# Storing the neighbour axis ahead of the node axis in a graph-convolution kernel

## The chip, the cores and the metric

The kernel runs on one core of one Trainium2 chip. The metric is the device time of one execution in microseconds (us); the figure quoted is the median of several runs. Five engines work side by side and meet at semaphores: PE (TensorE, the matrix multiplier; its weight loads are listed as PEld), DVE (VectorE), ACT (ScalarE), POOL (GpSimd) and SP (SyncE, which starts the DMAs here). On-chip data lie in SBUF; PE writes its results to PSUM, from which ACT or DVE take them.

## The reference

The input is 16 images of 96 channels, 64 by 64 pixels, all float32. Two layers follow each other.

```python
# layer 0: graph convolution over windows of 8 x 8 pixels (64 nodes)
y = affine(conv1x1(x, fc1_w, fc1_b), fc1_s, fc1_t)
nodes = ...                                # (window, 64 nodes, 96)
idx = knn_idx(nodes, 9)                    # the 9 nearest nodes, the node itself among them
x_j = jax.vmap(lambda n, i: n[i])(nodes, idx)
feat = jnp.concatenate([x_i, x_j - x_i], axis=-1)
h = jnp.einsum('bnkc,oc->bnko', feat, ew) + eb      # 192 outputs for each node and neighbour
h = jax.nn.gelu(h * es + et, approximate=False)
h = jnp.max(h, axis=2)                     # over the 9 neighbours
x = affine(conv1x1(window_reverse(h), fc2_w, fc2_b), fc2_s, fc2_t) + x
# layer 1: inverted bottleneck
h = relu(bn(conv1x1(x, w1)))               # 96 -> 576 channels
h = relu(bn(depthwise3x3(h, wd)))
x = x + bn(conv1x1(h, w2))                 # 576 -> 96
```

## The kernel before

**Units of work.** An image has 64 windows, taken two at a time: 32 pairs an image, 512 in all (`PAIRS`, `NPAIRS`). One pass of the loop body is a slot, and in slot P every engine works on pieces of several pairs at once. A strip is 16 image rows of layer 1; it takes eight slots of its own (`SLOTS`), and there are 64 strips. Each engine's program is written out by hand in the function `image` of its block, in a fixed order, and engines wait for each other only through semaphores.

**One pair.** PE computes the scores of pair P + 3 (`scores`). DVE takes the eight largest, their indices, and a small feature from the indices (`largest`, `indices`, `feature_a`). ACT squares it (`feature_square`), PE transposes it and multiplies it with a constant (`feature_transpose`, `expand`), so that the PSUM tile `pone` holds, for each of the KN = 8 neighbours k and each of the 64 nodes n, a value from which a relu makes a one-hot column. That relu is `onehot` on ACT: it writes the one-hot matrix into `MV`, 64 partitions by 512 columns for each window. PE multiplies `VU` (the node values already multiplied with the layer's weights) by `MV` (`gather`, three parts of 512 columns) and the ninth neighbour, the node itself, by an identity kept in the last 64 columns of `MV` (`gather_self`, 192 columns). ACT applies gelu to the three parts (`gelu`) and to the self part (`gelu_self`) and writes all into one tile `g` of 3 x 64 x 9 = 1728 values per partition. DVE takes the maximum over the nine (`maxima`) into `hid`.

**The two orders.** In `pone` the neighbour axis k is the slow one and the node axis n the fast one. In `MV`, and so in `pg` and `g`, n is the slow one and k the fast one. ACT changes the order in `onehot`: it reads `pone` at steps of 64 elements and writes `MV` contiguously. `gelu` writes `g` in runs of eight values with one left free; `gelu_self` fills that one, so it writes single values nine elements apart. `maxima` reads `g` contiguously.

**Other work in the same slots.** The list `misc_jobs` puts the 1x1 convolutions, the norms and the two wide convolutions of layer 1 into PE and ACT between the steps of a pair; the depthwise convolution is 40 `tap` instructions a strip on DVE, of which four to six stand in each slot (`TAP_COUNTS`), and the first tap of each channel group is on ACT (`tap0`). On DVE a slot is: two taps, `largest`, perhaps `normalise`, a tap, `indices`, a tap, `feature_a`, `maxima` of pair P - 1, the other taps. PE's scores of pair P wait for the indices of the pair before (`idx_ready`).

Of the kernel before, what the change touches and what calls it, by code (L numbers as in the profile page):

```python
# [4 lines left out]
B, C, H, W = 16, 96, 64, 64  # L5
WS = 8
NODES = WS * WS
O = 2 * C
KN = 8
# [11 lines left out]
ONE128 = 128  # L21
# [129 lines left out]
def due(count):  # L151

    return not isinstance(count, int) or count > 0


def build(nc, x, p97, p128, rows97, consts, consts128, consts16, out):
    f32, f16, u32 = mybir.dt.float32, mybir.dt.float16, mybir.dt.uint32
    ALU, ACT, AX = mybir.AluOpType, mybir.ActivationFunctionType, mybir.AxisListType
    ctx = ExitStack()
    with ctx:  # L160
        def sb(name, shape, dt=f32):
            return ctx.enter_context(nc.sbuf_tensor(name, shape, dt))

        def pb(name, shape):
            return ctx.enter_context(nc.psum_tensor(name, shape, f32))

        def sem(name):
            return ctx.enter_context(nc.semaphore(name))
# [19 lines left out]
        def col97(k):  # L188
# [13 lines left out]
        eye = cst[:, 81:81 + NODES]  # L202
# [20 lines left out]
        feat = sb("feat", [128, 2, 128], f16)  # L223
        featT = sb("featT", [128, 2, NODES], f16)
        VU = sb("VU", [128, 2, 2, O])
        MV = sb("MV", [128, 2, 2, (KN + 1) * NODES])
        g = sb("g", [128, 2, 3, NODES, KN + 1])
        gflat = g[:, 0].rearrange("p c n k -> p (c n k)")
        c16f = gflat[:, 0:C16]
        r97 = g[0:C + 1, 1].rearrange("p c n k -> p (c n k)")[:, 0:3 * O]  # L230
        hid = sb("hid", [128, 2, PPC, 3, NODES])
        x1 = sb("x1", [C, H, W])
        hpad = sb("hpad", [128, 5, STRIP + 2, PADW])
# [5 lines left out]
        pself = pb("pself", [128, 512])  # L239
        pone = pb("pone", [128, KN, NODES])  # L240
        pvu = pb("pvu", [128, 512])
        pg = [pb(f"pg{k}", [128, 512]) for k in range(2)]
# [19 lines left out]
        hid_ready, tap0_done, tap_done, relu_done = (sem(n) for n in (  # L262
            "hid_ready", "tap0_done", "tap_done", "relu_done"))
# [118 lines left out]
        def _(pe):  # L382
# [145 lines left out]
            def gather(P, p, part):  # L528
                n = 3 * P + part

                if due(count := n - 1):
                    pe.wait_ge(gelu_done, count)
                ps = pg[(3 * p + part) % 2]
                r = p % 2
                cols = [MV[:, r, w, 0:KN * NODES] for w in range(2)]
                if part < 2:
                    last = nc.tensor.matmul(ps[:, :], VU[:, r, part, 0:ONE128], cols[part], start=True, stop=True)  # L537
                else:
                    for w in range(2):
                        last = nc.tensor.matmul(ps[64 * w:64 * w + 64, :], VU[:, r, w, ONE128:O], cols[w],  # L540
                                                start=True, stop=True)
                last.then_inc(gather_ready, 1)

            def gather_self(P, p):
                r = p % 2

                pe.wait_ge(featT_evac, P + 3 if not isinstance(P, int) else min(P + 3, NPAIRS))
                for w in range(2):
                    nc.tensor.matmul(pself[:, 64 * w:64 * w + 64], VU[:, r, w, 0:ONE128], MV[:, r, w, KN * NODES:],  # L549
                                     start=True, stop=True)  # L550
                for w in range(2):
                    last = nc.tensor.matmul(pself[64 * w:64 * w + 64, 128:192], VU[:, r, w, ONE128:O],  # L552
                                            MV[:, r, w, KN * NODES:], start=True, stop=True)
                last.then_inc(self_ready, 1)

            pe.wait_ge(consts_ready, 1)
# [1 line left out]
            def image(b, p0, p1):  # L558
                for p in range(p0, p1):
# [7 lines left out]
                    if valid(P, NPAIRS):  # L567
                        if due(count := P + 1):
                            pe.wait_ge(onehot_ready, count)
                        if due(count := P + 1):  # L570
                            pe.wait_ge(vu_evac, count)
                        gather(P, p, 0)
# [6 lines left out]
                    if valid(P, NPAIRS):  # L579
                        gather(P, p, 1)  # L580
# [4 lines left out]
                    if valid(P, NPAIRS):  # L585
                        gather(P, p, 2)
                    for k in part_of(jobs, 2):
                        shared_job(b, p, k, jobs[k])
                    if valid(P, NPAIRS):
                        gather_self(P, p)  # L590
# [7 lines left out]
        def _(act):  # L598
# [100 lines left out]
            def onehot(P, p):  # L699
                act.wait_ge(onehot_in, P + 1)  # L700

                if due(count := P - 1):
                    act.wait_ge(self_ready, count)
                for w in range(2):
                    h = 64 * w
                    last = nc.scalar.activation(MV[h:h + 64, p % 2, w, 0:KN * NODES].rearrange("p (n k) -> p n k", k=KN),  # L706
                                                pone[h:h + 64, :, :].rearrange("p k n -> p n k"), ACT.Relu,
                                                bias=nbias[h:h + 64, :], scale=1.0)
                last.then_inc(onehot_ready, 1)

# [6 lines left out]
            def gelu(P, p, part):  # L717
                act.wait_ge(gather_ready, 3 * P + part + 1)
                if part == 0:

                    if due(count := P - 1):
                        act.wait_ge(hid_ready, count)
                nc.scalar.activation(g[:, p % 2, part, :, 0:KN],  # L723
                                     pg[(3 * p + part) % 2][:, :].rearrange("p (n k) -> p n k", k=KN),
                                     ACT.Gelu).then_inc(gelu_done, 1)

            def gelu_self(P, p):
                act.wait_ge(self_ready, P + 1)
                nc.scalar.activation(g[:, p % 2, :, :, KN],  # L729
                                     pself[:, 0:192].rearrange("p (c n) -> p c n", c=3),  # L730
                                     ACT.Gelu).then_inc(self_gelu, 1)

# [31 lines left out]
            def image(b, p0, p1):  # L764
                for p in range(p0, p1):
# [7 lines left out]
                    if valid(P, NPAIRS):  # L773
                        gelu(P, p, 0)
# [5 lines left out]
                    if valid(P + 1, NPAIRS):  # L780
                        onehot(P + 1, p + 1)
                    if valid(P + 2, NPAIRS):
                        featT_copy(P + 2, p + 2)
                    if valid(P, NPAIRS):
                        gelu(P, p, 1)
# [6 lines left out]
                    if valid(P, NPAIRS):  # L792
                        gelu(P, p, 2)
# [4 lines left out]
                    if valid(P, NPAIRS):  # L798
                        gelu_self(P, p)
# [5 lines left out]
                    for _, t, s, groups in due_in(RELU2_AT, b, p):  # L805
                        for gr in groups:
                            relu2(s, t % 2, gr)
# [5 lines left out]
        def _(dve):  # L813
            steps = [0]

            def step(ins):

                steps[0] += 1
                ins.then_inc(dve_setup, 1)
                dve.wait_ge(dve_setup, steps[0])  # L820
# [25 lines left out]
            for r in range(2):  # L846
                for w in range(2):
                    v, u = 64 * w, 64 * (1 - w)
                    nc.vector.tensor_copy(MV[v:v + 64, r, w, KN * NODES:], eye[v:v + 64, :])
                    nc.vector.tensor_copy(MV[u:u + 64, r, w, KN * NODES:], eye[u:u + 64, :])  # L850
                    step(nc.vector.tensor_copy(MV[u:u + 64, r, w, 0:KN * NODES].rearrange("p (n k) -> p n k", k=KN),
                                               eye[u:u + 64, :].unsqueeze(2).to_broadcast([64, NODES, KN])))

            es = r97[:, 0:O]
            step(nc.vector.tensor_tensor(wVU[:, 1, :], r97[:, O:2 * O], r97[:, 2 * O:3 * O], ALU.subtract))
# [58 lines left out]
            def maxima(P, p):  # L914
                c, j, r = (p % PAIRS) // PPC, p % PPC, p % 2
                if due(count := P + 1):
                    dve.wait_ge(self_gelu, count)
                nc.vector.tensor_reduce(hid[:, c % 2, j, :, :], g[:, r], op=ALU.max, axis=AX.X).then_inc(hid_ready, 1)  # L918

            def tap(s, sp_, gr, k):  # L920

# [122 lines left out]
```

## Time and profile before

| what | value |
|---|---|
| median of 3 runs | 4728.44 us (4724.27 to 4728.72) |
| the profiled execution | 4724.27 us, its span 4722.5 us |
| granted PE clock | 0.993 of full speed over the span |
| PE busy | 4573.2 us, 97% |
| DVE busy | 4099.6 us, 87% |
| ACT busy | 3835.1 us, 81% |
| POOL busy | 290.9 us, 6% |
| DMA | 83.58 MB, mean 18 GB/s |

The span runs from the first instruction to the last one; the execution's own time is 1.8 us longer. A share of busy time is an average over the whole span; matmuls overlap and their ends are modelled, so 97% does not mean that PE streams columns 97% of the time.

### The profile page before, as it was taken

What the parts mean: (1) busy time and instruction counts of PE and PEld (TensorE: products, weight loads), DVE (VectorE), ACT (ScalarE), POOL (GpSimd) and SP (SyncE); (2) the same over time, 40 slices, a digit from 0 to 9 for tenths busy, and PEclk for the clock granted to TensorE, in tenths of its full rate; (3) what the DMA queues carried; (4) which work ended last, traced back from release to release, by engine and by line L of the source; (5) the groups of instructions that cost most, each with busy time, mean ns of one, the idle gap of its engine ahead of it and who ended that gap; (6) DMA issues with size and microseconds to landing.
All of it is one profiled execution on the core that took longest, in us unless ns stands there. A gap on an engine that the chain in (4) does not pass through costs nothing.

```text
span 4722.5 us, 87472 instructions
## 1 busy us (share of the span) xinstructions
PE 4573.2 (97%) x28416; PEld 2568.5 (54%) x28416; DVE 4099.6 (87%) x5297; ACT 3835.1 (81%) x7749; POOL 290.9 (6%) x260
## 2 busy tenths in 40 slices
PE   5999999999999999999999999999999999999996
PEld 3555555555555555555555555555555555555553
DVE  3698888989888989888988899888899898888998
ACT  4888888888888878878888888888888888788884
POOL 0000000000000000000000000000000000000000
PEclk9999999999999999999999999999999999999997
DMA  1000000000000000010000000000000000100000
GB/s 43 16 16 20 11 27 13 18 20 18 18 14 25 11 22 18 11 28 10 20 20 11 27 11 19 21 18 18 14 25 11 22 18 11 27 11 13 13 8 12
DMA packets 33519, 83.58 MB, mean 18 GB/s; under 512 B 4674, under 2 KB 4930, under 8 KB 29956
## 3 DMA queue, kind: packets, MB, share of 16 engines
q1 hardware_dynamic: 33028, 77.38, 5.9%
q8 instruction: 265, 4.34, 0.4%
q14 instruction: 226, 1.85, 0.1%
HBM read 52.20 MB, written 25.17 MB: 16 GB/s over the span
## 4 chain that ended last, share of the span: by engine, by line
PE 86%; ACT 7%; DVE 4%; issue 3%; SPq 0%; DMA 0%; ACTq 0%; POOL 0%; DVEq 0%; POOLq 0%
PE pg L537 20%; PE pmisc L442 10%; PE pmisc L458 9%; PE pg L540 8%; PE pvu L524 7%; PE pself L549 4%; DVE acc L931 3%; PE pmisc L466 3%; PE pmisc L461 3%; PE pmisc L411 3%; PE pmisc L420 2%; PE pself L552 2%; PE pone L510 2%; PE pmisc L396 2%; PE pmisc L426 2%
## 5 line engine op out<-in xcount | busy, mean ns | idle before, releaser
L931 DVE SCALAR_TENSOR_TENSOR acc<-hpad,w,acc 128x1024 f32<-128x1024 f32 (+1 forms) x2560 | 2924.7, 1176 | 272.1 <-ACT acc L739 250.4
L537 PE MATMUL pg<-MV,VU 128*128 128x512 f32 x2048 | 1143.4, 640 | 44.7 <-ACT VU L714 40.5
L918 DVE TENSOR_REDUCE hid<-g 128x192 f32<-128x1728 f32 x512 | 996.2, 1946 | 0.9 <-ACT g L729 0.8
L723 ACT ACTIVATE g<-pg 128x512 f32<-128x512 f32 x1536 | 915.1, 596 | 94.9 <-PE pg L537 55.1
L706 ACT ACTIVATE MV<-pone,cst 64x512 f32<-64x512 f32 x1024 | 695.8, 680 | 9.6 <-PE pone L510 0.3
L442 PE MATMUL pmisc<-x,w 96*128 96x384 f32 (+1 forms) x1536 | 644.3, 501 | 11.6 <-ACT hpad L653 10.8
L653 ACT ACTIVATE hpad<-pmisc,sh,sc 128x384 f32<-128x384 f32 (+1 forms) x768 | 507.3, 661 | 49.3 <-PE pmisc L442 22.3
L458 PE MATMUL pmisc<-acc,w 128*96 128x256 f32 x2048 | 509.9, 392 | 26.2 <-ACT acc L746 22.4
L540 PE MATMUL pg<-MV,VU 128*64 128x512 f32 x2048 | 529.3, 593 | 0.5 <-ACT g L723 0.5
L442 PEld LDWEIGHTS pmisc<-x,w 96*128 96x128 f32 x1536 | 268.2, 191 | 414.8 <-issue 303.6
L458 PEld LDWEIGHTS pmisc<-acc,w 128*96 128x96 f32 x2048 | 317.0, 164 | 290.6 <-issue 169.3
L684 ACT ACTIVATE res<-pmisc,sc 96x256 f32<-96x256 f32 x256 | 119.9, 469 | 409.3 <-PE pmisc L466 409.3
L524 PE MATMUL pvu<-wVU,y 97*64 97x192 f32 x4096 | 445.9, 338 | 0.0
L524 PEld LDWEIGHTS pvu<-wVU,y 97*64 97x64 f32 x4096 | 256.8, 136 | 323.3 <-issue 291.3
L746 ACT ACTIVATE acc<-acc,shd,scd 128x1024 f32<-128x1024 f32 (+1 forms) x320 | 360.0, 1149 | 15.8 <-DVE acc L931 15.4
L549 PEld LDWEIGHTS pself<-MV,VU 128*128 128x128 f32 x2048 | 308.1, 191 | 117.8 <-issue 36.2
L882 DVE MAX8 top<-pscore 128x8 f32<-128x64 f32 x512 | 117.1, 229 | 280.7 <-PE pscore L489 276.4
L537 PEld LDWEIGHTS pg<-MV,VU 128*128 128x128 f32 x2048 | 307.9, 190 | 84.4 <-issue 55.0
L739 ACT ACTIVATE acc<-hpad,w 128x1024 f32<-128x1024 f32 (+1 forms) x320 | 335.1, 1048 | 0.0
L729 ACT ACTIVATE g<-pself 128x192 f32<-128x192 f32 x512 | 264.9, 517 | 32.8 <-PE pself L552 31.1
L549 PE MATMUL pself<-MV,VU 128*128 128x64 f32 x2048 | 286.5, 262 | 0.5 <-ACT featT L692 0.3
L367 POOL COPY xs<-xn 96x512 f32<-96x512 f32 x128 | 159.5, 1246 | 1972.7 <-DVE xn L912 1972.7
(98 smaller groups left out, 4883.8 us busy)
## 6 DMA issues: line engine op xcount, KB each, us to landing
xin<-in_x_dram SPq DMA_DIRECT2D x32, 768.0 KB, 5.7
xres<-in_x_dram SPq DMA_DIRECT2D x128, 192.0 KB, 2.5
out_dram<-res SPq DMA_DIRECT2D x128, 192.0 KB, 2.1
g<-in_consts_dram SPq DMA_DIRECT2D x1, 640.0 KB
w<-in_p_dram SPq DMA_DIRECT2D x1, 570.5 KB
w<-in_p_dram SPq DMA_DIRECT2D x1, 259.2 KB
g<-in_rows_dram SPq DMA_DIRECT2D x1, 218.2 KB
cst<-in_consts_dram SPq DMA_DIRECT2D x1, 72.5 KB
```

The source lines that it names most:

```text
L442: last = nc.tensor.matmul(ps[:, o:o + (hi - lo) * W], w1T[:, gr * 128:(gr + 1) * 128], x1[:, lo:hi, :], start=True, stop=True)
L458: nc.tensor.matmul(ps[0:C, 0:4 * W], w2T[:, gr, :], acc[:, par, gr, q * 4 * W:(q + 1) * 4 * W], start=(gr == 0), stop=False)
L524: last = nc.tensor.matmul(pvu[h:h + 64, O * w:O * (w + 1)], nodes, wVU[:, k, :], start=True, stop=True)
L537: last = nc.tensor.matmul(ps[:, :], VU[:, r, part, 0:ONE128], cols[part], start=True, stop=True)
L540: last = nc.tensor.matmul(ps[64 * w:64 * w + 64, :], VU[:, r, w, ONE128:O], cols[w], start=True, stop=True)
L549: nc.tensor.matmul(pself[:, 64 * w:64 * w + 64], VU[:, r, w, 0:ONE128], MV[:, r, w, KN * NODES:], start=True, stop=True)
L653: nc.scalar.activation(hpad[:, gr, r0:r1, 1:W + 1], ps[:, o:o + (r1 - r0) * W].rearrange("p (row col) -> p row col", col=W), ACT.Relu, bia ...
L706: last = nc.scalar.activation(MV[h:h + 64, p % 2, w, 0:KN * NODES].rearrange("p (n k) -> p n k", k=KN), pone[h:h + 64, :, :].rearrange("p ...
L723: nc.scalar.activation(g[:, p % 2, part, :, 0:KN], pg[(3 * p + part) % 2][:, :].rearrange("p (n k) -> p n k", k=KN), ACT.Gelu).then_inc(ge ...
L746: nc.scalar.activation(acc[:, par, gr, 0:n], acc[:, par, gr, 0:n], ACT.Relu, bias=shd[:, gr:gr + 1], scale=scd[:, gr:gr + 1]).then_inc(rel ...
L918: nc.vector.tensor_reduce(hid[:, c % 2, j, :, :], g[:, r], op=ALU.max, axis=AX.X).then_inc(hid_ready, 1)
L931: nc.vector.scalar_tensor_tensor(out=dst, in0=src, scalar=wk, in1=dst, op0=ALU.mult, op1=ALU.add).then_inc(tap_done, 1)
```

## The change

The axes n and k change places in `MV`, `pg` and `g`. `onehot` now reads `pone` and writes `MV` in the order in which `pone` lies. `gelu` writes 512 consecutive values. `gelu_self` writes three runs of 64 consecutive values. `maxima` reduces over k through a rearranged view, so that it reads `g` at steps of 64 elements (256 bytes), nine reads for each of the 192 results. The identity columns of `MV` are set by 8 copies instead of 12.

```diff
-        MV = sb("MV", [128, 2, 2, (KN + 1) * NODES])
-        g = sb("g", [128, 2, 3, NODES, KN + 1])
+        MV = sb("MV", [128, 2, 2, KN + 1, NODES])
+        g = sb("g", [128, 2, 3, KN + 1, NODES])
...
-                cols = [MV[:, r, w, 0:KN * NODES] for w in range(2)]
+                cols = [MV[:, r, w, 0:KN, :].rearrange("p k n -> p (k n)") for w in range(2)]
...
-                    last = nc.scalar.activation(MV[h:h + 64, p % 2, w, 0:KN * NODES].rearrange("p (n k) -> p n k", k=KN),
-                                                pone[h:h + 64, :, :].rearrange("p k n -> p n k"), ACT.Relu,
+                    last = nc.scalar.activation(MV[h:h + 64, p % 2, w, 0:KN, :], pone[h:h + 64, :, :], ACT.Relu,
                                                 bias=nbias[h:h + 64, :], scale=1.0)
...
-                nc.scalar.activation(g[:, p % 2, part, :, 0:KN],
-                                     pg[(3 * p + part) % 2][:, :].rearrange("p (n k) -> p n k", k=KN),
+                nc.scalar.activation(g[:, p % 2, part, 0:KN, :],
+                                     pg[(3 * p + part) % 2][:, :].rearrange("p (k n) -> p k n", k=KN),
                                      ACT.Gelu).then_inc(gelu_done, 1)
...
-                nc.scalar.activation(g[:, p % 2, :, :, KN],
+                nc.scalar.activation(g[:, p % 2, :, KN, :],
                                      pself[:, 0:192].rearrange("p (c n) -> p c n", c=3),
...
-                    nc.vector.tensor_copy(MV[v:v + 64, r, w, KN * NODES:], eye[v:v + 64, :])
-                    nc.vector.tensor_copy(MV[u:u + 64, r, w, KN * NODES:], eye[u:u + 64, :])
-                    step(nc.vector.tensor_copy(MV[u:u + 64, r, w, 0:KN * NODES].rearrange("p (n k) -> p n k", k=KN),
-                                               eye[u:u + 64, :].unsqueeze(2).to_broadcast([64, NODES, KN])))
+                    nc.vector.tensor_copy(MV[v:v + 64, r, w, KN, :], eye[v:v + 64, :])
+                    step(nc.vector.tensor_copy(MV[u:u + 64, r, w, :, :],
+                                               eye[u:u + 64, :].unsqueeze(1).to_broadcast([64, KN + 1, NODES])))
...
-                nc.vector.tensor_reduce(hid[:, c % 2, j, :, :], g[:, r], op=ALU.max, axis=AX.X).then_inc(hid_ready, 1)
+                nc.vector.tensor_reduce(hid[:, c % 2, j, :, :], g[:, r].rearrange("p c k n -> p c n k"),
+                                        op=ALU.max, axis=AX.X).then_inc(hid_ready, 1)
```

On ACT the instructions stand in the same order as before; what differs is the pattern of addresses. This is a piece of ACT's program in the first image, before the change (`g<-pg` is `gelu`, `g<-pself` is `gelu_self`, `MV<-pone` is `onehot`):

```order
L706 ACTIVATE MV<-pone,cst 64x512 x2
L692 ACTIVATE featT<-pself 128x64
L723 ACTIVATE g<-pg 128x64x8
L714 ACTIVATE VU<-pvu 128x384
L723 ACTIVATE g<-pg 128x64x8
L697 ACTIVATE feat<-feat 128x16
L729 ACTIVATE g<-pself 128x192
```

And this is the same piece after it:

```order
L706 ACTIVATE MV<-pone,cst 64x512 x2
L692 ACTIVATE featT<-pself 128x64
L722 ACTIVATE g<-pg 128x512
L713 ACTIVATE VU<-pvu 128x384
L722 ACTIVATE g<-pg 128x512
L697 ACTIVATE feat<-feat 128x16
L728 ACTIVATE g<-pself 128x3x64
```

Nothing moved. The output of `gelu` was 64 runs of 8 and is one run of 512; that of `gelu_self` was 192 separate values and is three runs of 64. Lines behind the edit have shifted by one or two.

On DVE the only instructions that come or go are the copies of the identity in the setup. Before, four groups of three:

```order
L844 CAST c<-g 128x1280
L849 COPY MV<-cst 64x64
L850 COPY MV<-cst 64x64
L851 COPY MV<-cst 64x512
L849 COPY MV<-cst 64x64
```

After, four groups of two:

```order
L843 CAST c<-g 128x1280
L848 COPY MV<-cst 64x64
L849 COPY MV<-cst 64x576
L848 COPY MV<-cst 64x64
```

One short copy of each group is gone and the long one is 64 columns longer. From there on DVE's order is the same, `maxima` included.

## Rows read from the trace of the kernel before

**Rows 1.** Waits of DVE in 2000 to 2283 us: waiter, awaited, total, times, longest
```profile
DVE acc L931 <- ACT acc L739: 16.4, 4, 4.1
DVE top L882 <- PE pscore L489: 13.7, 11, 4.2
DVE acc L931 <- issue: 1.9, 1, 1.9
```

**Rows 2.** Busy time of the engines in that window
```profile
core 0: us, PE busy (x) PEld busy (x) DVE busy (x) ACT busy (x) POOL busy (x), PEclk, DMA share, GB/s
2000.00:2283.00 283.00, 280.39 (x1754) 157.73 (x1753) 250.68 (x324) 235.04 (x474) 18.47 (x16) 1.00 0.06 18
```

**Rows 3.** Chain of waits, 2126 to 2153 us: start, us, what
```profile
2131.62 1.27 ACT diag L754 x4
2132.88 0.38 ACT VU L714
2133.26 0.23 issue
2133.50 1.12 PE pg L537 x2
2134.62 0.88 PE pmisc L411 x8
```

**Rows 4.** Busy time of the engines in that stretch, and in the one behind it
```profile
2126.30:2152.40 26.10, 24.10 (x168) 14.05 (x164) 24.49 (x31) 25.84 (x56) 2.83 (x2) 1.00 0.00 1
2152.40:2267.00 114.60, 114.60 (x707) 64.27 (x707) 102.70 (x134) 92.68 (x187) 6.40 (x6) 1.00 0.05 13
```

**Rows 5.** The reduction of `maxima` (line 918): duration ns min/median/max, first and last start
```profile
L918 DVE TENSOR_REDUCE hid<-g x512: 1936/1946/1968, 87.1 to 4606.9; 128x192 f32<-128x1728 f32 x171
```

**Rows 6.** Groups of instructions by line and shape: count, busy us, mean ns, idle before
```profile
L931 DVE SCALAR_TENSOR_TENSOR acc<-hpad,w,acc 128x1024 f32<-128x1024 f32 x2048 | 2588.8, 1284 | 272.1 <-ACT acc L739 250.4 <-issue 21.7
L931 DVE SCALAR_TENSOR_TENSOR acc<-hpad,w,acc 128x512 f32<-128x512 f32 x512 | 380.1, 742 | 0.0
```

**Rows 7.** The same view, ACT's instructions
```profile
L723 ACT ACTIVATE g<-pg 128x512 f32<-128x512 f32 x1536 | 915.1, 596 | 94.9 <-PE pg L537 55.1 <-PE pg L540 22.7 <-issue 13.3
L706 ACT ACTIVATE MV<-pone,cst 64x512 f32<-64x512 f32 x1024 | 695.8, 680 | 9.6 <-PE pone L510 0.3
L653 ACT ACTIVATE hpad<-pmisc,sh,sc 128x384 f32<-128x384 f32 x640 | 429.1, 671 | 49.3 <-PE pmisc L442 22.3 <-DVE acc L931 10.6
L739 ACT ACTIVATE acc<-hpad,w 128x1024 f32<-128x1024 f32 x256 | 289.3, 1130 | 0.0
L729 ACT ACTIVATE g<-pself 128x192 f32<-128x192 f32 x512 | 264.9, 517 | 32.8 <-PE pself L552 31.1
L692 ACT ACTIVATE featT<-pself 128x64 f16<-128x64 f32 x512 | 114.3, 223 | 12.7 <-PE pself L500 0.3
L636 ACT ACTIVATE x<-pmisc,l0sc 96x512 f32<-96x512 f32 x128 | 87.4, 683 | 124.5 <-PE pmisc L426 124.5
L631 ACT ACTIVATE invb<-pmisc 97x512 f32<-97x512 f32 x128 | 77.4, 605 | 17.6 <-PE pmisc L411 17.0
```

**Rows 8.** The same view, setup copies and writes with a step
```profile
L851 DVE COPY MV<-cst 64x512 f32<-64x512 f32 x4 | 1.7, 416 | 0.0
L850 DVE COPY MV<-cst 64x64 f32<-64x64 f32 x4 | 0.8, 189 | 0.1
L835 DVE MEMSET feat<- 128x128 uint32 x1 | 0.2, 165 | 0.0
L832 DVE MEMSET hpad<- 128x90 f32 x1 | 0.1, 133 | 0.3 <-DVE l0sc L829 0.3
L834 DVE MEMSET zrow<- 128x64 f32 x1 | 0.1, 112 | 0.0
```

**Rows 9.** POOL's first step of the norms (line 348): duration, first and last start
```profile
L348 POOL TENSOR_SCALAR clamped<-ssq x32: 247/288/297, 53.5 to 4387.7; 128x16 f32<-128x16 f32 x32
```

More of the change, by code:

```diff
@@ L225, in build @@
         VU = sb("VU", [128, 2, 2, O])
-        MV = sb("MV", [128, 2, 2, (KN + 1) * NODES])
-        g = sb("g", [128, 2, 3, NODES, KN + 1])
-        gflat = g[:, 0].rearrange("p c n k -> p (c n k)")
+        MV = sb("MV", [128, 2, 2, KN + 1, NODES])
+        g = sb("g", [128, 2, 3, KN + 1, NODES])
+        gflat = g[:, 0].rearrange("p c k n -> p (c k n)")
         c16f = gflat[:, 0:C16]
-        r97 = g[0:C + 1, 1].rearrange("p c n k -> p (c n k)")[:, 0:3 * O]
+        r97 = g[0:C + 1, 1].rearrange("p c k n -> p (c k n)")[:, 0:3 * O]
         hid = sb("hid", [128, 2, PPC, 3, NODES])
@@ L548, in gather_self @@
                 for w in range(2):
-                    nc.tensor.matmul(pself[:, 64 * w:64 * w + 64], VU[:, r, w, 0:ONE128], MV[:, r, w, KN * NODES:],
+                    nc.tensor.matmul(pself[:, 64 * w:64 * w + 64], VU[:, r, w, 0:ONE128], MV[:, r, w, KN, :],
                                      start=True, stop=True)
@@ L552, in gather_self @@
                     last = nc.tensor.matmul(pself[64 * w:64 * w + 64, 128:192], VU[:, r, w, ONE128:O],
-                                            MV[:, r, w, KN * NODES:], start=True, stop=True)
+                                            MV[:, r, w, KN, :], start=True, stop=True)
                 last.then_inc(self_ready, 1)
```

## The prediction

> **What bounds the kernel now.** I read the table of busy shares first: PE 97%, DVE 87%, ACT 81%. That ranks the engines but does not say who would notice a change of DVE or ACT. So I took a stretch of 283 us from the middle, about one image, and read the engines' busy time in it. PE is busy 280.39 us, DVE 250.68 us, ACT 235.04 us [rows 2]. The waits of DVE in the same stretch say where its other 32 us are: 16.4 us in front of a tap that needs the first tap from ACT, 13.7 us in front of the score maximum that needs PE, 1.9 us for its own earlier tap [rows 1]. So DVE is not the bound, but its room is small. The reduction starts 512 times, from 87.1 to 4606.9 us [rows 5], so a pair takes 4519.8 / 511 = 8.845 us. DVE is busy 250.68 / 283 of that, 7.835 us, and idle 1.01 us. This 1.01 us is the number against which every cost on DVE is held.
>
> The chain of waits runs through PE for most of the span. In one stretch, 2126 to 2152 us, it runs through ACT: the diagonals, the copy of `VU`, then the gather that waits for it [rows 3]. In those 26.10 us ACT is busy for 25.84, PE for 24.10. In the 114.6 us behind it PE is busy without a gap and ACT for 92.68 [rows 4]. The stretch belongs to the norms of a half image, which come 32 times [rows 9]. ACT's speed can pay there and hardly anywhere else.
>
> **The change, part by part.**
>
> *PE.* The gather reads the same 512 consecutive columns of `MV`, only filled in another order. No address, no count and no wait of PE changes: nothing.
>
> *`onehot` on ACT, 1024 instructions.* It loses the reading at steps of 64 elements. It takes 680 ns for 512 elements with a bias tile; the instruction of line 636, also 512 elements from PSUM with one bias tile but read in runs of eight, takes 683 ns [rows 7]. The long step in PSUM costs ACT nothing now, so nothing is saved. The Trainium skill, Advanced Engine Details and Errata, section PSUM Cachelines, wants every two consecutive elements to be contiguous for best throughput; it says so of matmuls. If that held for ACT's reads, this edit would be a gain. The trace speaks against it with the two durations just given.
>
> *`gelu` on ACT, 1536 instructions.* Before, it writes runs of eight. Two plain copies from PSUM give the contiguous rate: 605 ns for 512 elements and 223 ns for 64 [rows 7], so (605 - 223) / 448 = 0.853 ns an element and 223 - 64 x 0.853 = 168 ns fixed. `gelu` has 596 ns for 512, below that line's 605. Nothing to save.
>
> *`gelu_self` on ACT, 512 instructions.* By the same line 192 elements should take 168 + 192 x 0.853 = 332 ns. They take 517 ns [rows 7], which is (517 - 168) / 192 = 1.82 ns an element. What sets it apart is that every element goes 36 bytes from the last. After the change it writes runs of 64, so I expect 330 ns, 0.185 us saved a pair, 95 us of ACT's busy time in all. Where PE sets the pace that is hidden by PE. In an ACT-bound stretch there are three of them in 26 us, so 32 x 3 x 0.185 = 18 us could leave the span, if DVE does not take over.
>
> *`maxima` on DVE, 512 instructions.* This is the edit that decides. It takes 1946 ns for 1728 contiguous elements with a spread of 32 ns [rows 5]. After it, every element is 256 bytes from the last. No instruction of DVE in this trace reads SBUF so. The nearest rows on both sides are these. Lower end, no cost: `onehot`'s reads from PSUM at this very step are free, and DVE's memset of 90 separate elements takes 133 ns, on the line between the contiguous 64 elements (112 ns) and 128 elements (165 ns) [rows 8]. Upper end: `gelu_self`'s writes. It is the only instruction here with many single-element steps in SBUF, and it pays. DVE's contiguous rate is (1284 - 742) / 512 = 1.059 ns an element from the two sizes of the tap [rows 6]. Taken as a rate of the memory, 1.82 ns an element, the step adds 1728 x (1.82 - 1.059) = 1315 ns. Taken as a factor, 1.82 / 0.853 = 2.13 on DVE's rate, it adds 1728 x 1.059 x 1.13 = 2068 ns. So the cost is between 0 and 2.07 us a pair. The free rows are a read of PSUM and a very short write; the dear one is a long access of SBUF, as this is. I take the rate, 1.31 us, and expect a reduction of 3.26 us.
>
> The Trainium skill, Vector Engine (DVE) Microarchitecture Reference, section Measured stream behaviour on trn2, has DVE at full rate only while consecutive elements come in runs of at least two adjacent words, and gives 1.73 to 1.76 ns an element for a source that hops on every element. By 1.75 the estimate would be 1.19 us a pair instead of 1.31. No run here shows it yet; the 1.82 of `gelu_self` on ACT agrees with it. The same section speaks against it too: a one-source instruction whose read stream alternated between two regions ran at the full rate, and sources stepping by 24 words took 2.50 ns. I come back to both with the rivals.
>
> *The sum.* DVE's work a pair becomes 7.835 + 1.315 = 9.15 us, over today's period of 8.845. DVE becomes the bound. If its idle time vanished, the period would grow by 0.305 us, 511 x 0.305 = 156 us. Not all of it will. Behind the reduction stand, on DVE, the next slot's taps, the score maximum and the indices; PE's next scores wait for these indices, and ACT's write of `hpad` for the last taps of a group. I looked at whether the two waits of rows 1 survive. ACT's tap of group 1 comes after a write of `hpad` that needs the last tap of group 2; with DVE late there are the reduction (3.26) and three taps (1.28, 0.74, 1.28 [rows 6]), 6.6 us, between that tap and the one that needs ACT, and ACT has two writes of `hpad` (0.67 each), `gelu_self` (0.33) and the tap itself (1.13) to do, 2.8 us [rows 7]. PE gets the indices more than half a slot before DVE wants the scores. Both should nearly vanish; I leave an eighth of the 1.01 us, 0.12 us a pair, 61 us. The sum is 156 + 61 = 217 us. ACT's 18 us are hidden, since DVE is the bound there too (it is busy 24.49 of the 26.10 us already [rows 4]).
>
> *Setup on DVE.* Four copies of 189 ns go and four of 416 ns get an eighth longer [rows 8]: between 0.8 us less and, if the longer copies lost half their rate, 1.0 us more. I take nothing.
>
> Span 4722.5 + 217 = 4939.5, time 4941 us against the profiled execution's 4724.27. The median of the runs shown lies 4.2 us above that execution, well inside the uncertainty, so I forecast 4940. The case's own range comes from its two soft numbers: with 1.2 us and no idle left it is 4722.5 + 511 x 0.19 = 4820; with 1.31 us and 0.4 us of idle left it is 4722.5 + 511 x 0.705 = 5083.
>
> **The rivals.**
>
> *A, the forecast: the reduction takes about 3.2 us, DVE becomes the bound.* 4940 us. For it: the one long stepped access in SBUF pays 0.97 ns an element. Against it: a write on another engine stands in for a read.
>
> *B, the step is free for DVE's reads.* Then only ACT changes. The 18 us of the ACT-bound stretches come off: 4722.5 - 18 + 1.8 = 4706 us, 0.38% faster; with half of it, 4715. For it: the reads of `onehot` and the stepped memset. Against it: `gelu_self`. The skill's alternating read stream at the full rate would lead here.
>
> *C, the step costs a factor or more.* With 2.07 us DVE's pair is 9.90 us, the period grows by 1.06, 542 us, and with half the idle remainder of A it is 4722.5 + 542 + 30 = about 5295 us. By the skill's 2.50 ns for 24-word steps the added cost would be an estimated 2.5 us a pair and the time about 5510 us. The point from which DVE decides is an added 1.01 us a pair, or 1.64 ns an element; C lies far beyond it.
>
> *D, the step costs less than the room.* A cost of 0.3 to 1.0 us a pair fits into DVE's idle time on average. In a stretch where DVE is busy 24.49 of 26.10 us it does not fit, and there a loss takes the place of ACT's gain: 32 stretches with three reductions of 0.7 us less 1.6 us of room give 16 us, about 4740 us.
>
> That `gelu_self` does not get faster, because its 517 ns come from something else than the step, changes A and C by nothing and makes B "no change" with 4724 us.
>
> **How the numbers follow.** A 0.50, B 0.28, C 0.15, D 0.07. The likeliest is A, 4940 us, with 4820 to 5083 as its own range. The range for all has to take in B, since 0.28 is more than may be left out: its low end is 4700. With A, D and nine tenths of B it holds 0.82 when it reaches 5180, and I leave C out. What a measurement of this kernel can tell from no change is about 0.2%, 9.5 us. Faster by more: seven tenths of B, 0.20. Within: the rest of B and a little of D, 0.10. Slower: A, C and most of D, 0.70.
>
> **What the profile of the changed kernel would show.** The mean of the `maxima` group: 3.26 us by A, 1.95 by B, 4.0 or more by C. `gelu_self` at 330 ns, `gelu` at 596 and `onehot` at 680 unchanged. By A DVE's busy time rises to about 4770 us and its share to 97%, its waits for `pscore` and for ACT's first taps nearly vanish, and the chain of waits runs through line 930 and the reduction; PE shows waits for the indices or for taps. I am wrong if the reduction has its old duration, or if it has the forecast one and the waits of DVE stay as long as they are, which would give some 5400 us.

## The result and the profile after

| | before | after |
|---|---|---|
| median | 4728.55 us (4724.27 to 4728.72, 4 runs) | 4836.96 us (4835.97 to 4840.45, 4 runs) |
| span of the profiled execution | 4722.5 us | 4837.1 us |
| DVE busy | 4099.6 us | 4693.2 us |
| ACT busy | 3835.1 us | 3791.8 us |
| POOL busy | 290.9 us | 486.5 us |

The ratio of after to before is 1.0233, 95% interval 1.0216 to 1.025: the changed kernel is 2.3% slower. The forecast was 4940 us, within a range from 4700 to 5180. The direction came out and so did the main mechanism of case A, a slower reduction that makes DVE the bound. The size did not: the span was to grow by 217 us and grew by 114.6 us, so the forecast was 1.9 times what was measured.

The edited instructions after the change, by line and shape, with count, busy us, mean ns, and the idle time ahead of them:

```profile
L916 DVE TENSOR_REDUCE hid<-g 128x192 f32<-128x1728 f32 x512 | 1609.4, 3143 | 0.5 <-ACT g L728 0.5
L706 ACT ACTIVATE MV<-pone,cst 64x512 f32<-64x512 f32 x1024 | 694.6, 678 | 9.6 <-PE pone L510 0.4
L728 ACT ACTIVATE g<-pself 128x192 f32<-128x192 f32 x512 | 166.8, 326 | 26.3 <-PE pself L552 24.5
L849 DVE COPY MV<-cst 64x576 f32<-64x576 f32 x4 | 3.0, 747 | 0.1
L930 DVE SCALAR_TENSOR_TENSOR acc<-hpad,w,acc 128x1024 f32<-128x1024 f32 x2048 | 2582.5, 1282 | 25.8 <-ACT acc L738 25.8
```

`maxima` went from 1946 to 3143 ns; `gelu_self` from 517 to 326 ns; `onehot` stayed at 680, now 678 [rows 5, 7]. The taps, which were not touched, kept their 1284, now 1282 ns [rows 6]: the stepped read costs its own instruction and leaves the taps alone. The longer setup copy takes 747 instead of 416 ns [rows 8].

The reduction's durations and starts, and the same 283 us of the middle as in [rows 2]:

```profile
L916 DVE TENSOR_REDUCE hid<-g x512: 3090/3146/3232, 86.3 to 4720.4; 128x192 f32<-128x1728 f32 x171
...
2000.00:2283.00 283.00, 275.61 (x1716) 153.36 (x1715) 282.00 (x318) 230.46 (x471) 27.26 (x14) 1.00 0.06 17
```

A pair now takes (4720.4 - 86.3) / 511 = 9.069 us, 0.224 more than before; 511 x 0.224 = 114.5 us, which is the whole growth of the span, 114.6 us. DVE is busy 282.00 of 283 us. Its waits in that window, which were three lines and 32 us [rows 1], are this:

```profile
DVE acc L930 <- ACT acc L738: 1.0, 2, 0.6
```

Others wait for it instead. The waits on DVE over the whole span (waiter, awaited, us, times, longest):

```profile
ACT feat L697 <- DVE feat L897: 218.5, 188, 2.5
ACT g L722 <- DVE hid L916: 150.9, 141, 2.1
PEld pscore L487 <- DVE idx L887: 31.3, 53, 2.2
ACT hpad L653 <- DVE acc L930: 14.9, 19, 4.4
PE pscore L487 <- DVE idx L887: 8.2, 8, 2.1
```

The two large ones are on ACT: `feature_square` waits for the small feature, and the first `gelu` of a pair waits until `maxima` has released its half of `g`. The second kind passes on to PE:

```profile
PEld pg L540 <- ACT g L722: 54.3, 51, 1.3
PE pg L540 <- ACT g L722: 36.0, 48, 1.0
```

The chain that ended last, by engine, hides this. Before the change it reads:

```profile
PE 86%; ACT 7%; DVE 4%; issue 3%; SPq 0%; DMA 0%; ACTq 0%; POOL 0%; DVEq 0%; POOLq 0%
```

After the change:

```profile
PE 55%; DVE 20%; issue 13%; ACT 10%; DVEq 0%; SPq 0%; DMA 0%; ACTq 0%; POOL 0%; POOLq 0%
```

An engine busy 282 of 283 us holds only 20% of that chain, because PE is still nearly as full and the chain stays on an engine as long as nothing holds that engine up. The share of the chain says where it passed, not which engine sets the pace.

### The profile page after: what moved, and what is told of

It is laid out like the page before. It is cut to its first block, busy times and chain, and to the rows that moved or that the text cites. A ratio compares the mean times of both kernels' runs of the same rounds, so it can differ in the third digit from the quotient of the medians.

```text
span 4837.1 us, 87468 instructions
## 1 busy us (share of the span) xinstructions
PE 4619.9 (96%) x28416; PEld 2567.8 (53%) x28416; DVE 4693.2 (97%) x5293; ACT 3791.8 (78%) x7749; POOL 486.5 (10%) x260
## 4 chain that ended last, share of the span: by engine, by line
PE 55%; DVE 20%; issue 13%; ACT 10%; DVEq 0%; SPq 0%; DMA 0%; ACTq 0%; POOL 0%; POOLq 0%
DVE acc L930 13%; PE pg L537 11%; PE pmisc L458 8%; DVE hid L916 6%; PE pg L540 6%; PE pmisc L442 5%; PE pvu L524 4%; PE pself L549 3%; PE pmisc L466 2%; PE pmisc L461 2%; ACT diag L753 2%; PE pself L552 2%; ACT MV L706 2%; PE pmisc L403 2%; ACT g L722 2%
## 5 line engine op out<-in xcount | busy, mean ns | idle before, releaser
L930 DVE SCALAR_TENSOR_TENSOR acc<-hpad,w,acc 128x1024 f32<-128x1024 f32 (+1 forms) x2560 | 2917.3, 1174 | 25.8 <-ACT acc L738 25.8
L916 DVE TENSOR_REDUCE hid<-g 128x192 f32<-128x1728 f32 x512 | 1609.4, 3143 | 0.5 <-ACT g L728 0.5
L348 POOL TENSOR_SCALAR clamped<-ssq 128x16 f32<-128x16 f32 x32 | 93.2, 2911 | 2132.7 <-ACT ssq L624 2132.7
L697 ACT ACTIVATE feat<-feat 128x16 f16<-128x16 f16 x512 | 109.8, 214 | 220.9 <-DVE feat L897 218.5
```

The lines of the kernel that those rows point to most:

```text
L916: nc.vector.tensor_reduce(hid[:, c % 2, j, :, :], g[:, r].rearrange("p c k n -> p c n k"), op=ALU.max, axis=AX.X).then_inc(hid_ready, 1)
L930: nc.vector.scalar_tensor_tensor(out=dst, in0=src, scalar=wk, in1=dst, op0=ALU.mult, op1=ALU.add).then_inc(tap_done, 1)
```

## The experiments

Twelve kernels ran, in three groups, each beside runs of the kernel before on the same chip (its medians were 4726.55, 4726.55 and 4725.91 us). Ratios are to these, with 95% intervals.

**Is it the stepped read alone, and what is ACT's gain worth?** The changed kernel, but `maxima` reads the same values in address order, so it takes the maximum over the wrong nine.

```diff
-  g[:, r].rearrange("p c k n -> p c n k"),
+  g[:, r].rearrange("p c k n -> p (c k n)").rearrange("p (c n k) -> p c n k", c=3, k=KN + 1),
```

> The changed kernel with one difference: maxima reads the same 1728 values of g in the order of their addresses instead of at steps of 256 bytes, so the maximum is taken over the wrong nine values. All of ACT's new access patterns stay. Theory (the stepped read alone is the loss, and gelu_self's gain is real but hidden): the reduction is back at 1946 ns, gelu_self at 326 ns, time 4700 to 4715 us, that is about 18 us below the kernel before. Rival (something else in the change costs too, for instance the order of columns in MV on PE or the new writes of ACT): the time stays above 4750 us although the reduction is back at 1946 ns. Second rival (gelu_self's 0.19 us are hidden everywhere): 4722 to 4728 us, no change against the kernel before.

Measured: 4722.17 us, ratio 0.9991 (0.9982 to 1.0).

```profile
L916 DVE TENSOR_REDUCE hid<-g 128x192 f32<-128x1728 f32 x512 | 995.1, 1944 | 0.5 <-ACT g L728 0.5
L728 ACT ACTIVATE g<-pself 128x192 f32<-128x192 f32 x512 | 170.1, 332 | 32.7 <-PE pself L552 30.9
```

The loss goes with the stepped read. ACT's gain is there, 517 to 332 ns, but it brings 4.4 us in the medians, not 18: the 4700 to 4715 us of the expectation were missed, and the range of its second rival was met. The interval runs from a gain of 0.18% to none.

**Is it DVE's time, or does the stepped read hurt others too?** The kernel before with an added contiguous reduction.

```diff
+  nc.vector.tensor_reduce(spare[:, :], g[:, r].rearrange("p c n k -> p (c n) k")[:, 0:120, :],
+                          op=ALU.max, axis=AX.X)
   nc.vector.tensor_reduce(hid[:, c % 2, j, :, :], g[:, r], op=ALU.max, axis=AX.X).then_inc(hid_ready, 1)
```

> The kernel before, with one more contiguous reduction of 1080 values of g into a tile that nobody reads, ahead of maxima of each pair: about 1.25 us of DVE work more per pair, 1.2 us after overlap, and no stepped read. Theory (the loss is DVE occupancy alone: 7.84 + 1.20 us over a period of 8.845): 4830 to 4850 us, as the changed kernel; ACT waits for the reduction as there, and POOL's small steps of the norms stretch as there. Rival (the stepped read also costs its neighbours something, by holding a memory port against POOL or ACT): clearly less than the changed kernel, 4780 to 4810 us, and POOL's steps stay short.

Measured: 4833.92 us, ratio 1.0228 (1.0214 to 1.0242).

```profile
L919 DVE TENSOR_REDUCE spare<-g 128x120 f32<-128x1080 f32 x512 | 648.5, 1267 | 0.9 <-ACT g L730 0.8
...
ACT g L724 <- DVE hid L921: 132.2, 113, 1.9
```

The added reduction is recorded with 1.27 us, but the reduction behind it starts 1.19 us after it (the median), and that is close to the 1.20 us that the stepped read adds. DVE's busy time in the 283 us of the middle is nearly that of the changed kernel, 282.13 against 282.00 us:

```profile
2000.00:2283.00 283.00, 276.15 (x1724) 154.11 (x1725) 282.13 (x349) 233.07 (x474) 16.73 (x14) 1.00 0.06 17
```

So without any stepped read the same extra time on DVE gives the same loss, within the two intervals, and the same new wait of ACT. The loss is occupancy of DVE. POOL is a side matter, and there the expectation was only half met: the 16-element step of line 348 took 285 ns on average before, with a median of 288 [rows 9], 1168 ns with this dose and 2911 ns in the changed kernel. DVE is equally full in the last two, so its fullness alone does not set this time; what else does was not tested. POOL has 0% of the chain of waits in all of them.

The same with 57 instead of 120 groups of nine, half the dose:

> The kernel before, with one more contiguous reduction of 513 values of g into a tile that nobody reads, ahead of maxima: about 0.6 us of DVE work more per pair, DVE 8.44 us busy of a period of 8.845. Theory (DVE has a room of 1.0 us a pair and costs nothing until it is used up): the time stays within 0.3% of the kernel before, 4722 to 4740 us. Rival (costs on DVE count from the first microsecond in the stretches where DVE is already busy all the time): half of the 1.2 us dose's loss, 4770 to 4790 us.

Measured: 4733.66 us, ratio 1.0016 (1.0007 to 1.0025), inside the range of the theory. Its added reduction is recorded with 678 ns, and the next one starts 0.60 us after it. DVE's waits over the whole span shrank:

```profile
DVE acc L934 <- ACT acc L740: 147.0, 59, 6.8
DVE top L883 <- PE pscore L490: 119.0, 49, 6.6
```

They were 250.4 and 276.4 us over the span before (the first is in [rows 6]). The first 0.6 us a pair cost 7 us, the next 0.6 us cost 100. So the room of 1.01 us could be used.

**What does a stepped read cost?** The rows of nodes in `g` were cut into blocks of RUN nodes, stored as [part, block, neighbour, STEP places], so that `maxima` reads at steps of STEP words (4 bytes each); the results are the reference's. The reading side is shown here. The writes of `gelu` and `gelu_self` change with it: they now come in runs of RUN values.

```diff
-  g = sb("g", [128, 2, 3, KN + 1, NODES])
+  g = sb("g", [128, 2, 3, NODES // RUN, KN + 1, STEP])
...
-  g[:, r].rearrange("p c k n -> p c n k"),
+  g[:, r, :, :, :, 0:RUN].rearrange("p c m k t -> p c m t k"),
```

At 8 bytes (RUN 2, STEP 2):

> The changed kernel with g stored as [part, 32 blocks of nodes, 9 neighbours, 2 nodes]: maxima reads at steps of 8 bytes instead of 256, gelu and gelu_self write runs of two. The output is the reference's. Theory by 16-byte lines (two hits on a line are enough; the Trainium skill, SBUF - State Buffer, on cachelines): the reduction takes 1946 ns, the time is 4700 to 4715 us, better than both kernels. Theory by adjacent pairs (full rate only for runs of two adjacent words; the Trainium skill, Vector Engine (DVE) Microarchitecture Reference, Measured stream behaviour on trn2): the reduction takes 3.1 us or more, for its reads are never adjacent, the time is 4830 us or more; ACT's writes of pairs are at the full rate in both, gelu_self near 330 ns and gelu near 596.

At 260 bytes (RUN 64, STEP 65):

> The changed kernel with each row of 64 nodes in g padded to 65: maxima reads at steps of 260 bytes instead of 256. The output is the reference's. Theory (a step of any large size costs the same 1.73 ns an element): reduction 3.14 us, time 4830 to 4845 us. Rival (the cost of the changed kernel comes from the power of two, consecutive reads falling on one bank): the reduction is nearer to 1.95 us, the time below 4760 us.

At 16 bytes (RUN 4, STEP 4):

> g stored as [part, 16 blocks, 9 neighbours, 4 nodes]: maxima reads at steps of 16 bytes, so that no two consecutive reads fall in one 16-byte line; at 8 bytes the reduction had its old 1944 ns. The output is the reference's. Theory (the line is 16 bytes): the reduction is slow from here on, 3.1 us or more, time 4830 us or more. Rival (the line is longer, or steps cost only beyond 32 bytes): 1.95 us and 4725 to 4735 us.

At 64 bytes (RUN 16, STEP 16):

> g stored as [part, 4 blocks, 9 neighbours, 16 nodes]: maxima reads at steps of 64 bytes. The output is the reference's. Theory (a step of any large size costs the same): reduction 3.1 to 3.25 us, time 4835 to 4875 us. Rival (small steps cost more than large ones; the Trainium skill, Vector Engine (DVE) Microarchitecture Reference, has 2.50 ns an element for steps of 24 words, an estimated 4.4 us for this reduction): 4 us or more and 5200 us or more.

At 32 bytes (RUN 8, STEP 8):

> g stored as [part, 8 blocks, 9 neighbours, 8 nodes]: maxima reads at steps of 32 bytes; so far the reduction takes 1944 ns at 8 bytes, more than 3 us at 16, 64, 256 and 260. The output is the reference's. If the cost is one of leaving the 16-byte line, and a little more for the shortest such steps, it lies between that of 16 and that of 64 bytes, 3.1 to 3.4 us. If the banks of the memory play a part it is outside, as 260 bytes came out slower than 256.

At 80 bytes (RUN 16, STEP 20):

> g stored as [part, 4 blocks, 9 neighbours, 20 places of which 16 are used]: maxima reads at steps of 80 bytes, not a power of two. The output is the reference's. If only leaving the line counts: 3.1 to 3.25 us for the reduction, as at 64 and 256 bytes. If steps off a power of two cost more, as 260 against 256 bytes hints: 3.25 us or more, and up to the estimated 4.4 us that the 2.50 ns of the Trainium skill's 24-word steps would give.

Four of the six reductions, each from its own kernel. 8 bytes:

```profile
L917 DVE TENSOR_REDUCE hid<-g 128x192 f32<-128x1728 f32 x512 | 995.4, 1944 | 0.7 <-ACT g L729 0.7
```

16 bytes:

```profile
L917 DVE TENSOR_REDUCE hid<-g 128x192 f32<-128x1728 f32 x512 | 1683.0, 3287 | 0.5 <-ACT g L729 0.5
```

80 bytes:

```profile
L917 DVE TENSOR_REDUCE hid<-g 128x192 f32<-128x1728 f32 x512 | 1745.1, 3408 | 0.5 <-ACT g L729 0.5
```

260 bytes:

```profile
L917 DVE TENSOR_REDUCE hid<-g 128x192 f32<-128x1728 f32 x512 | 1663.7, 3249 | 0.5 <-ACT g L729 0.5
```

All of them, with the added time over 1946 ns divided by 1728 elements. The ratio of each is to the kernel before as it ran beside it; the row of 256 bytes is the result from above.

| step of the read | reduction | added per element | time of the kernel | ratio |
|---|---|---|---|---|
| 4 bytes (before) | 1946 ns | 0 | 4726.55 us | 1 |
| 8 bytes | 1944 ns | 0 | 4734.21 us | 1.0017 (1.0008 to 1.0026) |
| 16 bytes | 3287 ns | 0.78 ns | 4895.95 us | 1.0362 (1.0347 to 1.0378) |
| 32 bytes | 3335 ns | 0.80 ns | 4893.77 us | 1.0354 (1.0335 to 1.0373) |
| 64 bytes | 3099 ns | 0.67 ns | 4828.88 us | 1.0221 (1.0206 to 1.0237) |
| 80 bytes | 3408 ns | 0.85 ns | 4940.47 us | 1.0453 (1.0434 to 1.0472) |
| 256 bytes (the change) | 3143 ns | 0.69 ns | 4836.96 us | 1.0233 (1.0216 to 1.025) |
| 260 bytes | 3249 ns | 0.75 ns | 4871.62 us | 1.0311 (1.0295 to 1.0327) |

The cliff lies between 8 and 16 bytes. Beyond it the recorded cost is 0.67 to 0.85 ns an element, not rising with the length of the step; what orders it inside this band stays open. Two of the differences need care. From the start of the reduction to the start of the tap behind it are 3206 ns at 16 bytes and 3204 ns at 32 (medians over 496 places, 1862 ns before): the longer record at 32 bytes is not longer work, and the two kernels' times differ by 2 us. And the number of dimensions of the view is not the cost: the trace lists the free 8-byte read as [9, 2, 96] and the slow ones as [9, 4, 48] to [9, 64, 3].

Of the expectations, that for 16 bytes was met in full. At 8 bytes the reduction of the 16-byte-line theory was met, its 4700 to 4715 us were not (4734.21). At 260 bytes neither the theory (3.14 us, 4830 to 4845 us) nor the rival was: the power of two is not the culprit, for 260 bytes cost more than 256, and steps of any large size do not cost the same either. At 64 bytes the reduction lies at the lower end of its range and the time 6 us below its own. At 32 bytes the reduction lies inside 3.1 to 3.4 us, though not between those of 16 and 64 bytes, as was also expected. At 80 bytes the case for steps off a power of two was met.

A line of 16 bytes on which two reads are enough fits all of this, but a plain limit on the step, 8 bytes or somewhat more and below 16, would too; a step of 12 bytes, which could tell them apart, was not run. That a source must come in runs of adjacent words, as the Trainium skill, Vector Engine (DVE) Microarchitecture Reference, section Measured stream behaviour on trn2, has it, did not hold at 8 bytes, where only one in 18 reads is adjacent to the one before and the rate is full. Its 1.73 to 1.76 ns for a hopping source agrees with the change: 1.059 + 0.69 = 1.75 ns. Its 2.50 ns for 24-word steps was met nowhere; the step of 96 bytes itself was not run, the nearest, 80 bytes, gave 1.059 + 0.85 = 1.91 ns.

The kernel at 8 bytes is 8 us slower than before although its reduction is not. Its `gelu` writes runs of two values, where 596 ns were expected:

```profile
L723 ACT ACTIVATE g<-pg 128x512 f32<-128x512 f32 x1536 | 994.9, 648 | 106.5 <-PE pg L538 75.6 <-PE pg L541 22.4 <-issue 6.4
```

That is 52 ns more for each of 1536 instructions. It is the short runs: at 16 bytes, with runs of four and as many dimensions, `gelu` took 594 ns. That the 8 us come from it is likely, but no run separates it.

**A version better than both?** With the columns of `MV` and `pg` in the order [block of two nodes, neighbour, node], the reads stay at 8 bytes and `gelu` gets runs of 16 words.

```diff
-  g = sb("g", [128, 2, 3, KN + 1, NODES])
+  g = sb("g", [128, 2, 3, M, KN + 1, RUN])
...
-  last = nc.scalar.activation(MV[h:h + 64, p % 2, w, 0:KN, :], pone[h:h + 64, :, :], ACT.Relu,
+  last = nc.scalar.activation(MV[h:h + 64, p % 2, w, 0:KN * NODES].rearrange("p (m k t) -> p m k t", k=KN, t=RUN),
+                              pone[h:h + 64, :, :].rearrange("p k (m t) -> p m k t", t=RUN), ACT.Relu,
...
```

> A try at a kernel better than both: the columns of MV and pg in the order [32 blocks, 8 neighbours, 2 nodes], g as [part, 32 blocks, 9 neighbours, 2 nodes]. maxima reads at steps of 8 bytes, which cost nothing; gelu writes runs of 16 words, gelu_self runs of two, onehot reads PSUM in runs of two. The output is the reference's. Expected: reduction 1944 ns, gelu 596 (648 when it wrote runs of two), gelu_self 350, time 4718 to 4724 us, 0.1% below the kernel before, as with ACT's gain alone. Rival: onehot gets slower by its three-dimensional pattern, by 50 ns each, and the gain is gone: 4727 to 4735 us.

Measured: 4725.25 us, ratio 0.9997 (0.9988 to 1.0006). Reduction 1944 ns, `gelu` 601, `gelu_self` 350, `onehot` 679: the instructions took what was expected, within 5 ns. The time is 1 us above the expected range and below the rival's; the kernel is no faster than before within what can be measured.

**Why does ACT's gain bring so little?** Two kernels add a copy of 128 elements to ACT in the kernel before, in one behind `gelu_self`, in the other ahead of the copy of `VU`. The added line is the same in both:

```diff
+  nc.scalar.activation(spare[:, :], eye128[:, :], ACT.Copy)
```

> The kernel before, with one more copy of 128 elements into a tile that nobody reads, 0.3 us of ACT, right behind gelu_self in every slot. Theory (in the stretches where ACT is busy almost all the time the chain leaves ACT behind the copy of VU and comes back two gathers later, so what stands behind that copy has slack): a small loss, 4728 to 4738 us. Rival (in those stretches every 0.3 us counts, three slots in 32 stretches: 28 us, as the forecast for gelu_self had it the other way round): 4750 us or more.

> The same copy of 0.3 us on ACT, right ahead of the copy of VU in every slot, that is on the piece of the chain that runs through ACT. Theory (position decides): at least 32 x 3 x 0.27 = 26 us lost, 4750 us or more, and clearly more than with the copy behind gelu_self. Rival (ACT's total decides, not the place): the same time as with the copy behind gelu_self.

Measured: 4743.12 us, ratio 1.0037 (1.0023 to 1.0051), and 4748.99 us, ratio 1.0045 (1.0031 to 1.0059). Neither time lies in a range that was given in microseconds. The place matters little: the intervals overlap, and the medians lie 6 us apart, where the theory of position asked for clearly more with the second. That these 6 us are nothing is not shown, for only one run of the first kernel, 4745.28 us, lies above the lowest of the second, 4744.94. But 17 and 23 us are lost by the copy where the shortened `gelu_self` won only 4. The start times explain most of the difference. ACT's timeline in an ACT-bound stretch of the kernel before (start, us):

```profile
2134.29 0.52 ACT L729 ACTIVATE g<-pself 128x192 f32<-128x192 f32 x1
2134.58 1.13 ACT L739 ACTIVATE acc<-hpad,w 128x1024 f32<-128x1024 f32 x1
2135.59 1.24 ACT L746 ACTIVATE acc<-acc,shd,scd 128x1024 f32<-128x1024 f32 x1
```

The same place in the kernel with the contiguous reduction and the faster `gelu_self`:

```profile
2134.52 0.33 ACT L728 ACTIVATE g<-pself 128x192 f32<-128x192 f32 x1
2134.73 1.16 ACT L738 ACTIVATE acc<-hpad,w 128x1024 f32<-128x1024 f32 x1
2135.77 1.25 ACT L745 ACTIVATE acc<-acc,shd,scd 128x1024 f32<-128x1024 f32 x1
```

The recorded duration fell by 0.19 us. But the next instruction starts before the stepped write has ended: from the start of `gelu_self` to the start of the second instruction behind it are 1.30 us before and 1.25 us after. The medians over all 158 places where a first tap follows `gelu_self` say the same, 1.311 and 1.266 us; to the next instruction they are 0.304 and 0.227 us. Only 0.05 us is saved in the end, and 32 x 3 x 0.05 = 5 us agrees with the 4.4 measured. The added copy, by contrast, takes a full place in the row:

```profile
2014.54 0.51 ACT L730 ACTIVATE g<-pself 128x192 f32<-128x192 f32 x1
2014.83 0.32 ACT L801 ACTIVATE spare<-eye 128x128 f32<-128x128 f32 x1
2015.05 1.13 ACT L740 ACTIVATE acc<-hpad,w 128x1024 f32<-128x1024 f32 x1
```

It moves what is behind it by 0.22 us, and 32 x 3 x 0.22 = 21 us lies between the two losses of 17 and 23 us. The traces also show where it is lost. Take the time from each `gelu_self` to the next and compare the kernel with the copy behind it with the kernel before, slot by slot, over the 32 half images of 16 slots. Summed over the 32 half images, these times grow by 7.0, 7.4 and 7.2 us in three of the 16 slots, 21.6 us in all; the other thirteen together give back 3 us of it. In the contiguous kernel the same three slots shrink by 1.1, 1.3 and 1.0 us; its other slots grow by 5 us, but its profiled execution, 4727.63 us, was the slowest of its eleven. So three slots in 32 half images do count. Two of the three lie in the stretch that the prediction had found; the third, from 2205.6 us on, lies behind it, in the part where [rows 4] shows PE without a gap. That the count of three came out is partly luck.

## Why the prediction was right, and where it was off

**What bounds, and the room.** Right. The 1.01 us of DVE's idle time a pair was the number that decided: 0.6 us of it could be used for 7 us, 1.2 us could not. DVE's share of 97% came out; its busy time was 4693 us instead of 4770.

**PE, `onehot`, `gelu`: nothing.** Right. 680 against 678 ns, 596 against 594 ns; with the contiguous reduction the kernel is within 0.2% of before. The reading of `pone` at steps of 256 bytes was free, while the same step in SBUF on DVE cost 1.2 us an instruction.

**The reduction: 3.26 us.** This term was over-sized. It took 3.143 us, 1.197 us more instead of 1.315. The step that failed is the one that took 1.82 ns an element from `gelu_self` on ACT as a rate of the memory; the measured rate on DVE is 1.75 ns. That is 0.118 us a pair, 60 us of the 102 us by which the span was over-estimated. That it came so near is in part luck: the 1.82 ns are worked out from a recorded duration, and the instruction behind `gelu_self` starts only 0.08 us earlier once the step is gone, not 0.19. DVE's stepped read holds its engine for the whole of the added time, 1862 ns before and 3063 ns after from its start to that of the tap behind it. A read at steps of 8 bytes, which is free, shows too that a single-element step as such was not the cause.

**The idle time that remains: 0.12 us a pair.** Over-sized too. After the change DVE is busy 282.00 / 283 x 9.069 = 9.037 us a pair, and 7.835 + 1.197 = 9.032 by the prediction's own sum. What remains idle is 0.032 us, so 0.088 us a pair or 45 us were too much. The reasoning on the two waits was right in its direction: over the span they fell from 250.4 and 276.4 us to 25.8 and 49.0. The eighth that I left was a guess with no row behind it. The two terms together are 60 + 45 = 105 us, against the 102.4 us between 4939.5 and the span of 4837.1.

**New waits.** The prediction named PE's wait for the indices and `hpad`'s for the taps. Those are small, 39.5 and 14.9 us. It missed the largest: ACT waits for the small feature and, through the two halves of `g`, for `maxima` itself. It also expected the chain of waits to run through DVE; it holds 20% of it.

**`gelu_self` and rival B.** The instruction's 330 ns came out, 326. The price of B, 18 us, was mis-sized: it took the difference of two durations, where the start of the following instructions counts. B's time of 4706 us was out of reach: with a contiguous reduction, which costs what B assumed, 4722 us were measured.

**Rival C and D.** No step that was tried reached C's 2.07 us; the worst, 80 bytes, added 1.46 us. The half dose stands for D: 7 us lost where D had 16.

**Setup.** Four copies longer by 331 ns, less four of 189 ns: 0.6 us, inside the bounds. The lower bound should have read 0.55 us less instead of 0.8, since the eighth is added in any case.

## What to carry to other kernels

Divide an engine's idle time by the number of iterations before adding work to it: here 1.01 us a pair was the room, and a cost below it all but vanished while a cost above it came through as the excess. A reduction of float32 over a stepped view was free at steps of 8 bytes and cost some 0.7 to 0.85 ns an element at every step tried from 16 to 260 bytes. So look at both ends when choosing a layout: here the stepped read of 1728 elements cost DVE 1.2 us, while the stepped write of 192 elements had cost ACT 0.05 us. For what a shorter instruction gives back, read when the instructions behind it start, not how long it is recorded.

## What the runs showed of the hardware

- DVE's reduction of 1728 float32 in SBUF: 1944 ns at steps of 8 bytes, 3287 ns at 16, 3335 ns at 32, 3099 ns at 64, 3408 ns at 80, 3143 ns at 256, 3249 ns at 260. The Trainium skill, SBUF — State Buffer, the note on cachelines, asks for at least two hits in a line of 16 bytes; the cliff between 8 and 16 bytes is where that puts it. Its 4 float32 as what can be strided for free do not agree with a step of 4 float32, which took 3287 ns. Beyond the cliff the recorded cost varies by a quarter without order in the step.
- ACT's write of 192 single elements 36 bytes apart is recorded with 517 ns, in pairs 8 bytes long with 350, in runs of four with 325, in runs of 64 with 326; yet in the first case the next instruction starts only 0.08 us later than in the last, and the one behind it 0.05 us later.
- ACT's write of 512 elements takes 648 ns in runs of two, 594 ns in runs of four and 594 ns in one run.
- ACT's read from PSUM at steps of 256 bytes takes 680 ns for 512 elements, the same as in order, 678.
- DVE's copy with a repeated source takes 416 ns for 512 columns and 747 ns for 576, whose outermost dimension is nine instead of 64: more than the eighth that it grew.
- POOL's 16-element instruction takes 285 ns on average before, 1168 ns with the contiguous dose and 2911 ns in the changed kernel, although DVE is busy 282 of 283 us in both of the last two. At steps of 16 bytes it takes 3510 ns.
